# Weight loads split in two parts, later stores, bf16 QKV weights and a moved normalisation order in a fused attention and feed-forward kernel

**Profile.** How to read it: one execution, slowest core, us unless ns; L and a number is a source line. 1 busy time by engine, 2 the same in 40 slices (tenths; PEclk the granted TensorE clock), 3 DMA queues, 4 the chain that set the end, 5 groups by cost and what they waited for, 6 DMA issues and landing times.

```text
span 2752.2 us, 36248 instructions; the slowest of 8 cores (2712.4 to 2752.2 us)
## 1 busy us (share of the span) xinstructions
PE 2494.1 (91%) x11641; PEld 1130.1 (41%) x11641; DVE 1475.5 (54%) x1779; ACT 775.2 (28%) x1158; POOL 701.6 (25%) x1200
## 2 busy tenths in 40 slices
PE   4888988957768899999999999999999899999999
PEld 1443333423323344444444444444444344444444
DVE  5624552144443335776675336676674335676775
ACT  2432212122322223322442223412442223311320
POOL 3750522356632001122343001122343001110120
PEclk9899999978889899999999999999999999999999
DMA  8862657698869345457769236457759435446545
GB/s 207 204 189 55 181 179 155 144 239 187 209 223 163 89 77 181 169 188 242 240 196 234 66 83 208 159 182 235 256 183 184 95 76 176 176 161 202 215 160 169
DMA packets 262727, 477.34 MB, mean 173 GB/s; under 512 B 147088, under 2 KB 171664, under 8 KB 261008
## 3 DMA queue, kind: packets, MB, share of 16 engines
q1 hardware_dynamic: 216336, 368.07, 45.0%
q0 software_dynamic: 20096, 39.85, 9.4%
q10 hardware_dynamic: 26112, 67.12, 7.4%
HBM read 412.88 MB, written 68.42 MB: 175 GB/s over the span
## 4 chain that ended last, share of the span: by engine, by line
PE 72%; DMA 10%; DVE 5%; issue 4%; POOL 4%; ACT 3%; ACTq 1%; SPq 1%; DVEq 0%; POOLq 0%
PE psP L705 20%; PE psS L705 13%; PE psP L804 8%; PE psS L804 8%; PE psP L661 7%; PE psS L626 4%; DMA wr<-scr_gu 4%; PE psP L668 4%; DMA out<-acc 3%; PE psP L637 3%; PE psP L831 2%; DVE tmp L971 2%; PE psS L637 1%; DVE mx L928 1%; DMA xn<-xnst 1%
## 5 line engine op out<-in xcount | busy, mean ns | idle before, releaser
L971 DVE SCALAR_TENSOR_TENSOR tmp<-psP,tmp 128x1024 f32<-128x1024 f32 x288 | 352.6, 1224 | 419.2 <-PE psP L705 384.5
L705 PE MATMUL psS<-xs,wr 128*128 128x512 bf16 x2304 | 528.6, 379 | 5.4 <-ACT h L1136 5.4
L705 PE MATMUL psP<-xn,wr 128*128 128x512 bf16 x1536 | 376.9, 390 | 96.4 <-DMA wr<-scr_gu 71.1
L567 POOL TENSOR_TENSOR h<-tmp,sil 128x512 bf16<-128x512 f32 x96 | 111.1, 1157 | 1314.9 <-ACT sil L1171 1314.9
L971 DVE SCALAR_TENSOR_TENSOR tmp<-psS,tmp 128x1024 f32<-128x1024 f32 x288 | 350.4, 1217 | 46.4 <-PE psS L705 45.2
L705 PE MATMUL psP<-xs,wr 128*128 128x512 bf16 x1536 | 368.8, 383 | 0.0
L705 PEld LDWEIGHTS psS<-xs,wr 128*128 128x128 bf16 x2304 | 225.2, 98 | 277.9 <-issue 6.7
L661 PE MATMUL psP<-xn,h 128*128 128x512 bf16 x1024 | 240.2, 395 | 47.9 <-DVE acc L914 33.7
L705 PEld LDWEIGHTS psP<-xn,wr 128*128 128x128 bf16 x1536 | 151.5, 99 | 288.5 <-issue 117.3
L705 PEld LDWEIGHTS psP<-xs,wr 128*128 128x128 bf16 x1536 | 152.3, 99 | 188.4 <-issue 13.1
L804 PE MATMUL psP<-h,wr 128*128 128x512 bf16 x840 | 202.5, 385 | 25.9 <-DVE av L1015 17.1
(11 more groups left out here) (124 smaller groups left out, 2702.2 us busy)
## 6 DMA issues: line engine op xcount, KB each, us to landing
wr<-scr_gu SPq DMA_DIRECT2D x192, 896.0 KB, 7.6
wr<-scr_dn SPq DMA_DIRECT2D x98, 896.0 KB, 7.2
acc<-x_t ACTq DMA_DIRECT2D x32, 1024.0 KB, 13.0
out<-acc SPq DMA_DIRECT2D x30, 1024.0 KB, 9.8
xst<-x_in ACTq DMA_DIRECT2D x50, 512.0 KB, 6.2
h<-w_qkv POOLq DMA_DIRECT2D x12, 1024.0 KB, 19.2
scr_gu<-xs SPq DMA_DIRECT2D x18, 640.0 KB, 5.0
scr_dn<-acc SPq DMA_DIRECT2D x16, 560.0 KB, 5.3
```

The lines of the kernel that those rows point to most:

```text
L567: g.tensor_tensor(hpart(0, j), t3[:, 512:1024], sil[:, 0:512], ALU.mult).then_inc(*ev("hp", s, hf, j, C11))
L705: m = t.matmul(ps[:, mat * 512:(mat + 1) * 512], wr[:, w0: w0 + 128], mov, start=(start and dc == 0), stop=(dc == 3), skip_group_check=not ...
L971: v.scalar_tensor_tensor(dst, ps, sign * DEQ, other, ALU.mult, op).then_inc(*ev("chain", s, hf, j, key))
```

**Starting point.**

| | us |
|---|---|
| time, median of 3 runs | 2752.72 |
| lowest, highest | 2749.23, 2763.18 |
| time of the profiled execution | 2753.7 |
| its span (slowest core, core 3) | 2752.2 |
| spans of the 8 cores | 2712.4 to 2752.2 |
| TensorE busy (PE) | 2494.1 (91%) |
| VectorE (DVE), ScalarE (ACT), GpSimd (POOL) busy | 1475.5, 775.2, 701.6 |
| DMA traffic | 477.34 MB, 173 GB/s in the mean |

**Computes.**

```python
def reference(L0_attn_x, L0_attn_w_qkv, L0_attn_w_out, L0_attn_b_out, L0_ffn_w_gate, L0_ffn_w_up, L0_ffn_w_down):
    def _L0_attn_ref(x, w_qkv, w_out, b_out):
...
        scale = DIM_INNER ** (-0.5)
        qkv = jnp.einsum('bnd,ed->bne', x, w_qkv)
        q, k, v = jnp.split(qkv, 3, axis=-1)
        sim = jnp.einsum('bid,bjd->bij', q, k) * scale
...
        sim = jnp.where(causal[None], sim, -jnp.finfo(sim.dtype).max)
        attn = jax.nn.softmax(sim, axis=-1)
        out = jnp.einsum('bij,bjd->bid', attn, v)
        return jnp.einsum('bnd,od->bno', out, w_out) + b_out

    def _L0_ffn_ref(x, w_gate, w_up, w_down):
...
        wg = _dequant(w_gate, x.dtype)
        wu = _dequant(w_up, x.dtype)
        wd = _dequant(w_down, x.dtype)
        gate = jnp.einsum('bsd,hd->bsh', x, wg)
        up = jnp.einsum('bsd,hd->bsh', x, wu)
        h = jax.nn.silu(gate) * up
        return jnp.einsum('bsh,dh->bsd', h, wd)

    x = L0_attn_x
    xn = _layernorm(x, axis=-1)
    x = x + _L0_attn_ref(xn, L0_attn_w_qkv, L0_attn_w_out, L0_attn_b_out) + _L0_ffn_ref(xn, L0_ffn_w_gate, L0_ffn_w_up, L0_ffn_w_down)
    return x
```

**Patch.**

- The ring: part 0 of a gate/up unit is now the first 4096 columns (products 5, 4, 1 and 3), part 1 the other 3072. Part 0 of unit u+2 is issued when unit u has made its fourth product, part 1 of unit u+1 when unit u-1 has made its last; a unit waits for part 1 only before its fifth product. Down units go by halves in the same manner, without a change of layout.
- For this scr_gu interleaves gate and up blocks in the order of the products, and each gate/up store becomes three transfers in pieces of 512 columns instead of two in pieces of 2560 and 1024. GpSimd makes the five sums with five instructions instead of four.
- The stores of prepared gate/up and down weights are issued a unit or two later, behind loads of weights.
- The QKV weights, once cast, are stored to a bf16 scratch tensor (3 MB) in sequence 0, and read from there for sequences 1 to 3, through ScalarE's queue.
- In sequence 0's attention, the normalisation (L), its transposes (T) and the statistics (B, G) take other places in the order of steps; ScalarE does an AT step ahead of the S step that stood before it.
- LN_UNIT_0, the units of sequence 0 in which tiles of sequence 1 are normalised, changes for tiles 1 to 6: from units 14, 15, 19, 21, 23, 25 to units 15, 20, 21, 23, 24, 26. Tiles 8 to 15 stay in units 29 to 36. DN_CAST moves two casts from unit 19 to 20.

```diff
@@ -31,6 +31,8 @@
 
 WI = {5: 0, 2: 1, 1: 2, 6: 3, 7: 4, 3: 5, 4: 6}
 
+QUAD = (5, 4, 1, 3, 2, 7, 6)
+
 XI = {1: 0, 3: 1, 4: 2, 6: 3, 7: 4}
 DOWN = (2, 6, 3, 4, 1, 7, 5)
 LAST = {0: 6, 1: 6, 2: 3, 3: 4}
@@ -40,7 +42,7 @@
 DBANKS = ((4, 5, 2, 3), (6, 7, 0, 1))
 
 LN_UNIT = {13: 0, 15: 1, 17: 2, 19: 3, 21: 4, 23: 5, 25: 6, 27: 7, 29: 8, 30: 9, 31: 10, 32: 11, 33: 12, 34: 13, 35: 14, 36: 15}
-LN_UNIT_0 = {13: 0, 14: 1, 15: 2, 19: 3, 21: 4, 23: 5, 25: 6, 27: 7, 29: 8, 30: 9, 31: 10, 32: 11, 33: 12, 34: 13, 35: 14, 36: 15}
+LN_UNIT_0 = {13: 0, 15: 1, 20: 2, 21: 3, 23: 4, 24: 5, 26: 6, 27: 7, 29: 8, 30: 9, 31: 10, 32: 11, 33: 12, 34: 13, 35: 14, 36: 15}
 
 
 PLAIN = range(NQ, NQ + 4)
@@ -49,7 +51,7 @@
 GU_FIRST = 18
 
 DN_PREP = {15: (0, 1), 21: (2, 3), 22: (4,), 23: (5, 6), 24: (7,), 25: (8, 9), 26: (10,), 27: (11, 12), 28: (13,), 29: (14, 15)}
-DN_CAST = {14: (0, 1), 19: (2, 3, 4, 5), 22: (6, 7), 23: (8,), 24: (9, 10), 25: (11,), 26: (12, 13), 27: (14,), 28: (15,)}
+DN_CAST = {14: (0, 1), 19: (2, 3), 20: (4, 5), 22: (6, 7), 23: (8,), 24: (9, 10), 25: (11,), 26: (12, 13), 27: (14,), 28: (15,)}
 
 MAGIC = float(0x5F3759DF)
 GROUPS = ((0, 2), (2, 5), (5, 9), (9, 13), (13, 16))
@@ -94,47 +96,43 @@
         o += [("L", 2), ("T", 1), ("L", 3), ("T", 2), ("L", 4), ("T", 3)]
     o += [("K", 0, eb) for eb in range(4)] + [("Q", 0, eb) for eb in range(4)]
     if s == 0:
-        o += [("B", 5), ("B", 6), ("B", 7), ("B", 8), ("G", 2)]
+        o += [("B", 5), ("B", 6), ("B", 7), ("B", 8), ("G", 2), ("L", 5), ("T", 4)]
+    ahead = {0: [("B", 9), ("B", 10)], 1: [("B", 11), ("B", 12)], 2: [("G", 3)], 4: [("B", 13), ("B", 14)], 5: [("B", 15)], 6: [("G", 4)]}
+
+    def score(x):
+        r = [("T", x + 5)] if s == 0 and x + 5 < NT else []
+        r += [("S", x)]
+        return r
+
+    def behind(x):
+        r = list(ahead.get(x, ())) if s == 0 else []
+        return r + ([("L", x + 6)] if s == 0 and x + 6 < NT else [])
+
+    def before(j):
+        r = []
+        if s == 0 and 0 <= j - 1 < FIRST_DMA_T:
+            r += [("AT", j - 1)]
+        if s == 0 and 0 <= j < FIRST_DMA_T:
+            r += [("PT", j)]
+        return r
+
     for tc in range(4):
         i = 4 * tc
-
-        def stats(n):
-            r = [("B", i + 9 + n)] if s == 0 and i + 9 + n < min(NT, i + 13) else []
-            return r + ([("G", 3 + tc)] if r and i + 9 + n == (12, 15)[tc] else [])
-
-        ln = s == 0 and tc < 3
         nxt = tc < 3
-
-        def before(j):
-            r = []
-            if s == 0 and 0 <= j - 1 < FIRST_DMA_T:
-                r += [("AT", j - 1)]
-            if s == 0 and 0 <= j < FIRST_DMA_T:
-                r += [("PT", j)]
-            return r
-
-        o += [("S", i)] + before(i - 1) + [("V", i), ("V", i + 1)]
-        if ln:
-            o += stats(0) + [("L", i + 5), ("T", i + 4)]
+        o += score(i) + before(i - 1) + [("V", i), ("V", i + 1)] + behind(i)
         if i > 0:
             o += [("AV", i - 1)]
-        o += [("S", i + 1)] + before(i) + [("V", i + 2)]
+        o += score(i + 1) + before(i) + [("V", i + 2)]
         if nxt:
             o += [("V", i + 3)]
-        if ln:
-            o += stats(1) + [("L", i + 6), ("T", i + 5)]
-        o += [("AV", i)]
-        o += [("S", i + 2)] + before(i + 1)
-        if ln:
-            o += stats(2) + [("L", i + 7), ("T", i + 6)]
+        o += behind(i + 1) + [("AV", i)]
+        o += score(i + 2) + before(i + 1) + behind(i + 2)
         if nxt:
-            if ln:
-                o += stats(3) + ([("L", i + 8)] if i + 8 < NT else []) + [("T", i + 7)]
             o += [("K", tc + 1, eb) for eb in range(3)]
         else:
             o += [("V", i + 3)]
         o += [("AV", i + 1)]
-        o += [("S", i + 3)] + before(i + 2 if nxt else -2)
+        o += score(i + 3) + before(i + 2 if nxt else -2) + behind(i + 3)
         if nxt:
             o += [("K", tc + 1, 3)] + [("Q", tc + 1, eb) for eb in range(4)]
             o += [("AV", i + 2)]
...
@@ -314,34 +313,38 @@
         def sync_prog(q):
             q.dma_start(out=bias[:, :], in_=b_out).then_inc(*ev("BL", by=16))
 
-            def weights(s, u):
+            def weights(s, u, part):
+
                 slot = slot_of(s, u)
                 old = unit_at(s, u, -2)
                 if old is not None:
-                    unit_done(*old)
+
+                    unit_done(*old, 1 if u % (NQ + NM) < NQ <= old[1] % (NQ + NM) else part)
                 hf, j = divmod(u, NQ + NM)
-                if s == 0 and hf == 0:
+                if part == 0 and s == 0 and hf == 0:
                     for idx in (2 * j, 2 * j + 1):
                         q.wait_ge(*at(f"GS{idx % 3}", idx))
                         q.wait_ge(*at(f"GR{idx % 3}", idx))
-                if s == 0 and hf == 1 and j == NQ:
+                if part == 0 and s == 0 and hf == 1 and j == NQ:
                     for n in range(12, 16):
                         q.wait_ge(*at(f"DS{n % 4}", n))
                         q.wait_ge(*at(f"DR{n % 4}", n))
-                if s == 0 and u < 2:
+                if part == 0 and s == 0 and u < 2:
                     q.wait_ge(*at("nrm", 0, NT - 1))
                 src = scr_gu[j] if j < NQ else scr_dn[WI[DOWN[j - NQ]]]
-                q.dma_start(out=wr[:, slot * 7168: slot * 7168 + 3584], in_=src[:, 0:3584]).then_inc(*ev(f"WA{slot}", s, u, by=16))
-                q.dma_start(out=wr[:, slot * 7168 + 3584: slot * 7168 + 7168], in_=src[:, 3584:7168]).then_inc(*ev(f"WB{slot}", s, u, by=16))
-
-            def unit_done(s, u):
+                cut = 4096 if j < NQ else 3584
+                a, b = ((0, cut), (cut, 7168))[part]
+                q.dma_start(out=wr[:, slot * 7168 + a: slot * 7168 + b], in_=src[:, a:b]).then_inc(*ev(f"W{'AB'[part]}{slot}", s, u, by=16))
+
+            def unit_done(s, u, part):
+
                 hf, j = divmod(u, NQ + NM)
                 if j < NQ:
-                    q.wait_ge(*at("m", s, hf, j, 6))
+                    q.wait_ge(*at("m", s, hf, j, 3 if part == 0 else 6))
                 elif plain(s, u):
-                    q.wait_ge(*at("dn", 0, 0, u - NQ, 1, 1))
+                    q.wait_ge(*at("dn", 0, 0, u - NQ, part, 1))
                 else:
-                    q.wait_ge(*at("dn", s, hf, j - NQ, 3))
+                    q.wait_ge(*at("dn", s, hf, j - NQ, 1 if part == 0 else 3))
 
             def xn_T(s, ti):
                 q.wait_ge(*at("nrm", s, ti))
@@ -357,9 +360,11 @@
 
             def gu_store(idx):
                 j, mat = divmod(idx, 2)
+                to = scr_gu[j].rearrange("p (k m c) -> p k m c", m=2, c=512)[:, :, mat, :]
                 q.wait_ge(*at("gp", idx))
-                q.dma_start(out=scr_gu[j][:, mat * 3584: mat * 3584 + 2560], in_=sum_gu(idx)).then_inc(*ev(f"GS{idx % 3}", idx, by=16))
-                q.dma_start(out=scr_gu[j][:, mat * 3584 + 2560: mat * 3584 + 3584], in_=raw_gu(idx)[:, 0:1024]).then_inc(*ev(f"GR{idx % 3}", idx, by=16))
+                q.dma_start(out=to[:, 0:5:2, :], in_=sum_gu(idx)[:, 0:1536].rearrange("p (k c) -> p k c", c=512)).then_inc(*ev(f"GS{idx % 3}", idx, 0, by=16))
+                q.dma_start(out=to[:, 5:7, :], in_=sum_gu(idx)[:, 1536:2560].rearrange("p (k c) -> p k c", c=512)).then_inc(*ev(f"GS{idx % 3}", idx, by=16))
+                q.dma_start(out=to[:, 1:4:2, :], in_=raw_gu(idx)[:, 0:1024].rearrange("p (k c) -> p k c", c=512)).then_inc(*ev(f"GR{idx % 3}", idx, by=16))
 
             def dn_store(n):
                 o, part = divmod(n, 4)
@@ -383,11 +388,15 @@
 
             for s in range(NSEQ):
                 if s == 0:
+                    for p in (0, 2, 1):
+                        q.wait_ge(*at(f"WQ{p}", 0))
+                        q.dma_start(out=scr_qkv[p], in_=h[:, 6144 + p * 4096: 6144 + (p + 1) * 4096]).then_inc(*ev(f"WS{p}", by=16))
                     for idx in range(GU_FIRST):
                         gu_store(idx)
                         if idx == GU_FIRST - 4:
-                            weights(0, 0)
-                            weights(0, 1)
+                            weights(0, 0, 0)
+                            weights(0, 0, 1)
+                            weights(0, 1, 0)
                 else:
                     xn_T(s, 15)
                     store(s - 1, 1, C11)
@@ -398,35 +407,43 @@
                         if dma_t(s, i):
                             prob_T(s, i)
                         if i == 12 and s > 0:
-                            weights(s, 0)
+                            weights(s, 0, 0)
+                            weights(s, 0, 1)
+                            weights(s, 1, 0)
                     elif kind == "AV" and dma_t(s, i):
                         av_T(s, i)
                 for u in units(s):
                     hf, j = divmod(u, NQ + NM)
-                    nxt = unit_at(s, u, 1)
-                    if nxt is not None and nxt[0] == s and not plain(*nxt) and (s, u) != (0, 0):
-                        weights(*nxt)
```

(98 more changed lines are left out.)

**After the run.** Change in run time: -3.9%.

| | before | after |
|---|---|---|
| time, us, median | 2755.8 (2749.23 to 2763.18) | 2650.95 (2641.8 to 2652.33) |
| ratio, with 95% interval | | 0.9612 (0.9578 to 0.9646) |
| span of the profiled execution, slowest core | 2752.2 (core 3) | 2649.1 (core 1) |

The kernel is 3.9% faster, 105 us. Ratios are to the kernel before, run beside each experiment: 2752 us beside the first four, 2765 us beside the last three.

What follows compares the result with a forecast made beforehand. The prediction took TensorE, busy 91% of the span, to bound the kernel. Its terms summed as 40 + 10 + 12 + 5 - 7 = 60 us, giving 2693 us, with a range of 2655 to 2738 us.

Steps and rivals of the forecast that it cites:

- The kernel gets faster because the first sequence and the seams hold what can be won.: Whole kernel: TensorE hardly waits from the second sequence on; gains lie in the first sequence and seams, 60 us in all.
- Rows normalised one step ahead: Start of the first sequence: normalising rows one step ahead takes about 10 us off TensorE's 37.3 us wait for them.
- 3 MB of QKV stores in a start where DMA is busy at 0.91 cost time.: Start: these stores, together with gate/up stores in smaller pieces, cost about 7 us.
- Each wait for gate/up weights is a load issued too late: First sequence: 12 waits, 71.1 us; part 0 leaving earlier and part 1 wanted later take 40 us off.
- The DMA share of 0.86 keeps the rest of the 71.1 us.: Between 640 and 760 us: DMA's busy share keeps what remains of the gate/up weight waits after 40 us are won.
- the rival: First sequence held by DMA throughput: earlier issue wins nothing, stores and short pieces delay; about 2780 us; slower by over 0.5%, 0.09.
- QKV weights in half the bytes: Two seams: output stores land sooner than beside three transfers of 35.4 us, taking 12 us off 33.7 us of waits.
- The higher clock: TensorE: idling less, it is granted a higher clock, which gives some 5 us more.

Runs made afterwards that it cites:

- the first four: Kernel after with: attention order undone, 0.9676; part 0 issued with part 1, 0.9615; prepared-weight stores in their own unit, 0.9708; QKV weights in float32, 0.9782.
- the last three: Kernel before with new order, 0.9917; the same plus GpSimd's wait, 0.9835; kernel after with part 0 late and stores back, 0.9691.
- the seven kernels with the new order: Kernel after; it with part 0 late, stores back, both, or float32 QKV; kernel before with the order alone, or order and wait; 2647.5 to 2743.3 us.
- all nine kernels: The kernel before, the kernel after and the seven changed kernels of the follow-up experiments; 2647.5 to 2755.8 us.

**Why the prediction named the right direction and not the size.**

The main cause. The kernel became 105 us faster (2755.8 to 2650.95 us), and the largest piece is the first sequence's attention, 250 to 203 us (stage lengths are medians of the 8 cores in the profiled execution). Of its 47 us, the new order of steps gives 20 us (put alone into the kernel before: 230 us). The other 27 us come from VectorE's groups of small operations on row statistics running less beside GpSimd's sums: one wait of GpSimd more, until the third group has ended, brought the attention to 211 us, and the last 8 us go with a fifth group that took 7.9 us instead of 15.2 us. Over the 56 cores of the seven kernels with the new order the attention took 1.15 us more for each us that the five groups took beyond 3.4 us each, and no core lay more than 4 us off that line. The order is worth more once the overlap is gone: taken out of the kernel after it gives back 35 us, and 14 us of them are won again in the gate/up stages. Then come 37 us in the gate/up stages of the first sequence, of which 27 us are the place of the stores in SyncE's queue and 10 us are not attributed, and 19 us net at the seams between sequences, of which 15 us are the QKV weights (read as float32 through GpSimd's queue again, the attentions of sequences 1 to 3 and the last down units took 618 us together, against 603 us).

Point by point:

- *The kernel gets faster because the first sequence and the seams hold what can be won.* Right. In the last sequence the first gate/up, the first down and the second gate/up stage took 154.5, 84.8 and 145.2 us before and after alike.
- *Rows normalised one step ahead take about 10 us off the 37.3 us that TensorE waits for them.* This is the step that failed. The attention got 47 us shorter, and that wait fell by 4.6 us only (to 32.7 us). The term was sized from the longest wait of the start alone. The waits of the kernel before for the same stretch, 0 to 330 us, show what was passed over:

```profile
...
PE psP L677 <- ACT h L1136: 10.8, 1, 10.8
PE psP L661 <- ACT xn L1119: 7.5, 4, 2.1
...
PE psP L637 <- ACT av L1142: 5.5, 2, 2.8
PE psP L705 <- ACT av L1142: 5.4, 1, 5.4
PE psP L668 <- ACT av L1142: 4.2, 2, 2.4
...
PE psP L661 <- ACT av L1142: 2.2, 1, 2.2
```

  ScalarE's copies of transposed attention rows (L1142) cost 17.3 us, standing behind the next exponential in ScalarE's program, and the exchange of the two steps was in the diff; the new order with the exchange leaves 0.8 us (the exchange was not tried by itself). The 10.8 us for the first exponential (L1136) are the end of a chain that runs through VectorE's third group of statistics: 13 operations of 0.17 us that took 15.1 us, as GpSimd's sums ran beside them. The Trainium skill, page "SBUF — State Buffer", section "Who interferes with whom", says that a VectorE operation with two SBUF inputs, or in a two-port mode, and GpSimd share a port pair under an exclusive lock. By that rule, the trace agrees: an operation of 0.17 us took 1.00 to 5.87 us and ended as GpSimd's did, and with GpSimd started later the third group took 3.4 us on every core. The prediction had no term for this overlap.
- *3 MB of QKV stores in a start where DMA is busy at 0.91 cost time.* Wrong in sign. With the stores and the bf16 loads taken out, the first attention was 228 us and not 203 us. The stores delay GpSimd's first sums from 47 to 56 us, past VectorE's third group. It is a lucky side effect of a delay; one wait in GpSimd's program did the same for the kernel before without a store.
- *Each wait for gate/up weights is a load issued too late, and the earlier issue of part 0, with the later need of part 1, takes 40 us off the 71.1 us.* The size of the term is near by luck (the stages lost 37 us): "issued too late" is right, but the earlier issue did not mend it. With part 0 issued as late as before, everything else of the change in place, the kernel took 2647.5 us, ratio 0.9615 against 0.9612. With the stores of prepared weights back in their own unit it took 2671.75 us, and TensorE waited 60.5 us for gate/up weights again. SyncE's queue runs in program order, and a store that waited for GpSimd's sums (130.7 us of waiting between 540 and 761 us) held up loads whose slot was free; with the stores one unit on, the queue waits 54.8 us there. The prediction had that half in one clause, that stores no longer stand before loads, and gave it no number. The later need of part 1 was not tried by itself.
- *The DMA share of 0.86 keeps the rest of the 71.1 us.* Not so: in the like stretch of the kernel after DMA moved 245 GB/s instead of 211 GB/s, and with that the rival falls too that DMA throughput holds the first sequence (2780 us). What kept part of the gain was another engine: in the first sequence the waits for VectorE's result in the same units grew from 17.6 to 29.5 us in the median of the cores.
- *QKV weights in half the bytes take 12 us off the seams.* The way was right and the size low: the attentions of sequences 1 to 3 lost 33 us in the median of the cores, and their spread over the cores narrowed (a single one took 138 to 168 us before, 138 to 145 us after). Whether the bytes did it stays open, as the loads also went to ScalarE's queue and leave 21 us earlier in the last down stage. The step lacked the return: down units now wait 32.0 us instead of 8.2 us for scr_dn on the slowest core, 22.7 us of it in sequence 0, and the last down stages of sequences 1 and 2 take 14 us more in the median of the cores (185 against 170 us). The QKV loads beside them are not shown to be the whole cause: the kernel before with the new order alone, which still reads float32, took 185 us there as well. What holds over all nine kernels is the sum of those attentions and last down stages: 595 to 603 us in the five that read bf16, 618 to 629 us in the four that read float32. With float32 loads the whole kernel loses 46 us. On its slowest core the first attention took 229 us, and late output stores were met at each seam (165, 147 and 167 us, where the slowest core of the kernel after has 203 us and 145, 139 and 139 us).
- *The higher clock gives 5 us more.* Too low, and it can't be a term of its own: from 60 to 160 us TensorE was granted 0.88 before and 0.98 after, and ran 458 matmuls before and 580 after. In the first attention its busy time for the same 955 matmuls fell from 170.8 to 160.5 us, 10 us in that stage alone. The stretches of before and after, slowest cores:

```profile
60.00:160.00 100.00, 79.47 (x458) 39.70 (x459) 59.50 (x112) 43.05 (x63) 73.77 (x63) 0.88 0.84 199
```

```profile
60.00:160.00 100.00, 94.03 (x580) 48.62 (x578) 53.05 (x117) 47.95 (x68) 69.76 (x69) 0.98 0.81 192
```

- *Sum.* 40 us for the gate/up weights, 10 for the attention, 12 for the seams, 5 for the clock and -7 for the stores were forecast, 60 us. The stages say 37 (clock included), 47 (clock and stores included) and 19 us, 103 us. The difference of 43 us is 37 us of the attention term, 7 us of the seams and the 7 us of cost that did not come, less 3 us of the gate/up term and the 5 us of clock that are inside the others.

**What to carry to other kernels.**

When a stage is to be shortened, add up all waits of that stage and not the longest one: a diff that exchanges two steps is priced by the wait of the step that moves ahead. In a queue that runs in program order, look at what its own waits are for: a store that waits for a producer in front of a load whose buffer is free costs more than the moment at which the load is allowed to leave. And when two parts of a change undone one by one give back 35 us and 25 us of a gain of 47 us, look for an overlap of engines that only one of the schedules has: an operation that takes many times its usual 0.17 us and ends with another engine's operation is the sign.

**What the runs showed of the hardware.**

- A VectorE operation of 0.17 us on 4 columns lasts 1.00 us beside a stream of GpSimd sums of 1.15 us. Operations with one SBUF input (TENSOR_SCALAR, L872 to L876) were held up as those with two were.
- Of the 4680 such operations in the five groups of all cores of the nine kernels, 448 took over 0.3 us. Each of them ended within 0.12 us of the end of a GpSimd sum, and of the 4213 with no sum beside them none was held up.
- The long ones, of 4.5 us and more (5.87 us in the kernel before, until four sums in a row were through; 11.80 us in the kernel with the one wait), mostly began while GpSimd issued a DMA with sums behind it: 97 of 111. Of the 102 operations that began in such an issue and ran into the sums behind it, 97 were held up that long.
- Between 60 and 160 us one wait of GpSimd moved the granted clock from 0.87 to 0.95 and TensorE's busy time from 78.28 to 86.10 us, on the slowest cores of the two kernels.
- Three transfers of 1024 KB took 35.4 us to land with a cast through GpSimd's queue in the kernel before, and 24.8 us as bf16 through ScalarE's in the kernel after. With the float32 loads put back into the kernel after, its chain that ended last went through output stores at each seam (26 to 47 us); in the kernel after it goes through weights of down units there (15 to 28 us).
